# Expert layer: five experts of every other tile on ScalarE, deviations by logarithm and exponential

**Profile.** One profiled execution on the slowest core, in us unless ns is written; L12 is line 12 of the kernel. 1 busy time (PEld: TensorE's weight loads), 2 busy tenths in 40 slices (PEclk: granted clock), 3 DMA queues, 4 the chain that ended last, 5 costly groups with the idle time before them and its releaser, 6 DMA issues. The chain is left out here.

```text
span 5193.4 us, 136697 instructions
## 1 busy us (share of the span) xinstructions
PE 4847.4 (93%) x38519; PEld 3622.6 (70%) x38519; DVE 3936.1 (76%) x9088; ACT 3769.2 (73%) x8417; POOL 3416.4 (66%) x6649
## 2 busy tenths in 40 slices
PE   4999999999999999999999999996999999999998
PEld 3677677777677777777777777674777777777776
DVE  4666667766667667676677666675899999999999
ACT  2777777777777777777777677775778788777887
POOL 5455555555555555564565555554899989989998
PEclk9999999999999999999999999998999999999999
DMA  2666676666676676666666666666112112112112
GB/s 75 159 167 160 155 171 157 162 168 153 160 168 160 163 169 162 161 159 161 163 158 163 164 157 157 167 161 177 50 67 68 67 67 72 67 67 69 66 67 68
DMA packets 343448, 681.83 MB, mean 131 GB/s; under 512 B 70188, under 2 KB 109352, under 8 KB 342632
## 3 DMA queue, kind: packets, MB, share of 16 engines
q1 hardware_dynamic: 334832, 670.38, 50.9%
q10 hardware_dynamic: 7800, 2.01, 0.2%
HBM read 174.66 MB, written 108.53 MB: 55 GB/s over the span
## 5 line engine op out<-in xcount | busy, mean ns | idle before, releaser
L684 DVE TENSOR_REDUCE neg_max<-ps_s 128x4 f32<-128x1024 f32 x975 | 1189.6, 1220 | 550.2 <-PE ps_s L385 542.8
L530 ACT ACTIVATE prob<-ps_t 128x1024 f32<-128x1024 f32 x972 | 995.1, 1024 | 491.3 <-PE ps_t L401 485.4
L422 PE MATMUL ps_o<-prob,v_sb 128*32 128x256 f32 x7776 | 1027.9, 385 | 15.9 <-ACT prob L530 15.8
L1291 ACT ACTIVATE scaled<-ps_y,gate 128x128 f32<-128x128 f32 x3072 | 887.0, 388 | 114.6 <-PE ps_y L1233 101.5
L1408 DVE SCALAR_TENSOR_TENSOR part<-ps_y,gate,part 128x128 f32<-128x128 f32 x2304 | 790.1, 343 | 35.7
L401 PE MATMUL ps_t<-st 97*128 97x256 f32 x3888 | 664.5, 293 | 42.7 <-DMA st<-max_rows 42.5
L385 PE MATMUL ps_s<-st 96*128 96x256 f32 x3900 | 663.8, 293 | 30.0 <-DVE neg_max L684 21.1
L422 PE MATMUL ps_r<-prob,ones 128*32 128x256 f32 x5184 | 685.3, 385 | 0.0
L401 PEld LDWEIGHTS ps_t<-st 97*128 97x128 f32 x3888 | 546.1, 190 | 177.5 <-DMA st<-max_rows 82.6
L666 DVE SCALAR_TENSOR_TENSOR nat<-ps_w,qk_bias,nat 128x512 fp32r<-128x512 f32 x492 | 366.6, 745 | 371.3 <-ACT nat L569 371.3
L1233 PE MATMUL ps_y<-e_hi,t_hi 128*128 128x512 f32 x1536 | 555.3, 443 | 90.0 <-DVE part L1408 61.6
(11 more groups left out here) (174 smaller groups left out, 11544.0 us busy)
## 6 DMA issues: line engine op xcount, KB each, us to landing
st<-nat SPq DMA_DIRECT2D x1312, 192.0 KB, 4.0
st<-nat SPq DMA_DIRECT2D x1312, 96.0 KB, 3.3
t_in<-mixed SPq DMA_DIRECT2D x105, 512.0 KB, 3.7
out_dram<-t_out SPq DMA_DIRECT2D x192, 256.0 KB, 2.2
y<-in_x_dram SPq DMA_DIRECT2D x152, 256.0 KB, 2.8
acc<-in_x_dram SPq DMA_DIRECT2D x148, 256.0 KB, 3.1
mixed<-acc SPq DMA_DIRECT2D x111, 256.0 KB, 2.6
mixed<-acc SPq DMA_DIRECT2D x185, 128.0 KB, 2.4
```

Of the source, the lines that this page charges most:

```text
L422: mm = pe.matmul(bank[first:first + HD, cols], left, prob[:, h, half * SEQ:(half + 1) * SEQ], start=(half == 0), stop=(half == 1), tile_po ...
L530: act.activation(prob[:, 2 * pair:2 * pair + 2, :].rearrange("p h s -> p (h s)"), ps_t[:], ACT.Exp, scale=SCALE).then_inc(exp_done, 1)
L684: dve.tensor_reduce(neg_max[:, k % 2, 4 * pair:4 * pair + 4], ps_s[:].rearrange("p (a t) -> p a t", a=4), AX.X, ALU.max, negate=True).then ...
L1291: last = act.activation(scaled[:, p, slot % 2, e - ON_DVE, :], ps_y[y][1][:, (e - ON_DVE) * D:(e - ON_DVE + 1) * D], ACT.Copy, scale=gate[ ...
```

**Old kernel.**

- time, median of 3 (lowest, highest): 5185.71 us (5179.82, 5201.26)
- profiled execution, its time: 5195.2 us
- profiled execution, its span: 5193.4 us
- busy over the span: TensorE, DVE, ScalarE, GpSimd: 93%, 76%, 73%, 66%
- DVE in the last 12 of 40 slices, tenths: 999999999999
- GpSimd in the last 12 of 40 slices, tenths: 989989989998
- weighing on ScalarE (line 1291), 128x128 x3072, busy: 887.0 us
- weighing on DVE (line 1408), 128x128 x2304, busy, mean: 790.1 us, 343 ns
- an add of 128x512 on GpSimd in the attention stage (line 901), mean: 1225 ns
- chain that ended last: GpSimd, issue, DVE, TensorE: 11%, 8%, 5%, 4% of the span

**Computes.**

```python
def _ln_t(v, eps=1e-5):
    m = jnp.mean(v, axis=-1, keepdims=True)
    s = jnp.var(v, axis=-1, keepdims=True)
    return (v - m) / jnp.sqrt(s + eps)

router_probs = jax.nn.softmax(x @ router_w + router_b, axis=-1)
top_p, top_i = jax.lax.top_k(router_probs, K)              # K = 2
top_p = top_p / jnp.sum(top_p, axis=-1, keepdims=True)
expert_out = jnp.einsum('bnd,edc->bnec', x, expert_w) + expert_b
gathered = jnp.take_along_axis(expert_out, top_i[..., None], axis=2)
out = jnp.einsum('bnk,bnkc->bnc', top_p, gathered)
...
t = t + _L0_ffn_ref(_ln_t(t), router_w, router_b, expert_w, expert_b)
```

**Change tried.** ScalarE also weighs expert 3 of every odd tile. It does so one tile later, between two of the products of the tile that follows, into a buffer of its own (`fifth`), and GpSimd adds it with an operation of 128x128. DVE weighs three experts of odd tiles and four of even ones. The inverse deviation of a batch, until now a power on GpSimd, becomes exp(-0.5 ln(variance)): GpSimd computes the variance, ScalarE a logarithm and an exponential, and GpSimd then the shift. Statistics and variances come two slots earlier. TensorE waits for the fifth product before it writes into that bank again. The helper for the variances now returns its last instruction, which changes nothing in the attention stage.

```diff
-STATS_LEAD, VARIANCES_LEAD, SCALES_LEAD, NORM_LEAD = 53, 45, 43, 40
+STATS_LEAD, VARIANCES_LEAD, RSTD_LEAD, SHIFTS_LEAD, NORM_LEAD = 55, 47, 45, 43, 40
+
+SCALE_STEPS = 7
...
+MOE_STEPS_A_TURN = RING * (TILES * 3 // 2 + SCALE_STEPS)
+
+
+def on_dve(slot):
+
+    return ON_DVE - slot % 2
...
+        fifth = sb("fifth", [TILE, PAIRS, D])
...
 
                     wait(pe, dve_read[y], before)
                     wait(pe, act_read[y], before)
+                    if slot % 2 == 0 and slot > 2 or slot == 0:
+                        wait(pe, fifth_scaled, TILES * RING // 2 * turn + (slot - 2) // 2 + (slot == 0))
+                    elif slot == 2:
+                        wait(pe, fifth_scaled, TILES * RING // 2 * turn)
...
+                def scales(turn, b):
+                    act.wait_ge(var_ready, RING * turn + b + 1)
+                    act.activation(ln_var[:], stat_tmp[:, 1, :], ACT.Ln).then_inc(ln_ready, 1)
+                    act.wait_ge(ln_ready, RING * turn + b + 1)
+                    act.activation(t_scale[:, b % 2, 0, :], ln_var[:], ACT.Exp, scale=-0.5).then_inc(rstd_ready, 1)
...
                     for e in range(ON_DVE, E):
+                        if e == FIFTH_BEFORE and slot % 2 == 0 and slot > 0:
+                            weigh_fifth(turn, slot - 1)
                         last = act.activation(scaled[:, p, slot % 2, e - ON_DVE, :],
                                               ps_y[y][1][:, (e - ON_DVE) * D:(e - ON_DVE + 1) * D], ACT.Copy,
                                               scale=gate[:, slot // MANY, slot % MANY, e:e + 1])
                     last.then_inc(act_read[y], 1)
+                    if slot == TILES * RING - 1:
+                        weigh_fifth(turn, slot)
+
+                def weigh_fifth(turn, slot):
+
+                    y, uses = y_bank(turn, slot)
+                    p, before = pair(turn, slot)
+                    act.wait_ge(dve_read[y], uses + 1)
+                    act.activation(fifth[:, p, :], ps_y[y][0][:, (ON_DVE - 1) * D:ON_DVE * D], ACT.Copy,
+                                   scale=gate[:, slot // MANY, slot % MANY, ON_DVE - 1:ON_DVE]).then_inc(fifth_scaled, 1)
...
                 def jobs(turn, slot):
+                    b = batch_at(slot, RSTD_LEAD)
+                    if b is not None:
+                        scales(turn, b)
...
-                        before = part[:, p, t % 2, e - 1, :]
-                        dve.wait_ge(sum_step, (ON_DVE - 1) * n + e)
+                        before = part[:, p, t % 2, e + t % 2 - 1, :]
+                        dve.wait_ge(sum_step, STEPS_A_PAIR * (TILES * RING // 2 * turn + slot // 2)
+                                    + (ON_DVE - 1) * (t % 2) + e)
                     ins = dve.scalar_tensor_tensor(
-                        out=part[:, p, t % 2, e, :], in0=ps_y[y][0][:, e * D:(e + 1) * D],
+                        out=part[:, p, t % 2, e + t % 2, :], in0=ps_y[y][0][:, e * D:(e + 1) * D],
                         scalar=gate[:, b // GROUP, slot % MANY, e:e + 1], in1=before, op0=ALU.mult, op1=ALU.add)
-                    if e < ON_DVE - 1:
+                    if e < on_dve(slot) - 1:
                         ins.then_inc(sum_step, 1)
                     else:
                         ins.then_inc(dve_read[y], 1)
...
                         for e in range(ON_DVE):
-                            weigh(turn, slot, e)
+                            if e < on_dve(slot):
+                                weigh(turn, slot, e)
...
                 def batch_variances(turn, b):
                     pool.wait_ge(counted, TILES * (RING * turn + b + 1))
                     wait(pool, scale_ready, RING * turn + b)
-                    variances(pool, done, settle, counts[:, b % 2, :, :], stat, D, EPS_TOKEN)
-
-                def batch_scales(turn, b):
-                    rstd(pool, done, settle, stat, t_scale[:, b % 2, 0, :], t_scale[:, b % 2, 1, :], minus_half[:],
-                         CONSTANT).then_inc(scale_ready, 1)
+                    variances(pool, done, settle, counts[:, b % 2, :, :], stat, D, EPS_TOKEN).then_inc(var_ready, 1)
+
+                def batch_shifts(turn, b):
+                    total, _, spread = stat
+                    pool.wait_ge(rstd_ready, RING * turn + b + 1)
+                    done(pool.tensor_tensor(spread, total, t_scale[:, b % 2, 0, :], ALU.mult))
+                    settle(True)
+                    pool.tensor_scalar(t_scale[:, b % 2, 1, :], spread, -0.5, CONSTANT, ALU.mult, ALU.add
+                                       ).then_inc(scale_ready, 1)
 
                 def scales(turn, slot):
                     b = batch_at(slot, VARIANCES_LEAD)
                     if b is not None:
                         batch_variances(turn, b)
-                    b = batch_at(slot, SCALES_LEAD)
+                    b = batch_at(slot, SHIFTS_LEAD)
                     if b is not None:
-                        batch_scales(turn, b)
+                        batch_shifts(turn, b)
...
+                def add_fifth(turn, slot, paired):
+                    p, _ = pair(turn, slot)
+                    pool.wait_ge(moe_step, paired)
+                    pool.wait_ge(fifth_scaled, TILES * RING // 2 * turn + slot // 2 + 1)
+                    done(pool.tensor_tensor(scaled[:, p, 1, 1, :], scaled[:, p, 1, 1, :], fifth[:, p, :], ALU.add))
+                    return steps_so_far()
...
                     for slot in range(0, TILES * RING, 2):
                         paired = add_pairs(turn, slot)
                         scales(turn, slot + 1)
+                        paired = add_fifth(turn, slot, paired)
                         halved = add_halves(turn, slot, paired)
                         add_dve_part(turn, slot, halved)
```

More of the change, by code:

```diff
@@ L137, in variances @@
     settle(True)
-    done(pool.tensor_scalar(diff, diff, 0.25, eps, ALU.mult, ALU.add))
+    return pool.tensor_scalar(diff, diff, 0.25, eps, ALU.mult, ALU.add)
 def rstd(pool, done, settle, tmp, scale_out, shift_out, minus_half, more=0.0):
@@ L861, in normalise_rows @@
                     t = [row_tmp[:, i, :] for i in range(5)]
-                    variances(pool, done, settle, row_stats[:, par, :, :], t[0:3], W, EPS_ROW)
+                    done(variances(pool, done, settle, row_stats[:, par, :, :], t[0:3], W, EPS_ROW))
                     rstd(pool, done, settle, t[0:3], t[3], t[4], minus_half[:]).then_inc(row_ready, 1)
@@ L875, in pixel_scales @@
                     t = [pix_tmp[:, i, :] for i in range(3)]
-                    variances(pool, done, settle, pix_stats[:, par, :, :], t, C, EPS_PIX)
+                    done(variances(pool, done, settle, pix_stats[:, par, :, :], t, C, EPS_PIX))
                     rstd(pool, done, settle, t, pix_scale[:, par, 0, :], pix_scale[:, par, 1, :],
@@ L967 @@
 ON_DVE = 4
+STEPS_A_PAIR = 5
+FIFTH_BEFORE = 6
 AUX = 2
@@ L988 @@
 GAP_LEAD = 8
-STATS_LEAD, VARIANCES_LEAD, SCALES_LEAD, NORM_LEAD = 53, 45, 43, 40
+STATS_LEAD, VARIANCES_LEAD, RSTD_LEAD, SHIFTS_LEAD, NORM_LEAD = 55, 47, 45, 43, 40
+SCALE_STEPS = 7
 FIRST = -STATS_LEAD
 LOADS_AHEAD = 9
-MOE_STEPS_A_TURN = RING * (TILES + RSTD_STEPS)
+MOE_STEPS_A_TURN = RING * (TILES * 3 // 2 + SCALE_STEPS)
+def on_dve(slot):
+    return ON_DVE - slot % 2
 def batch_at(slot, lead):
@@ L1051, in experts @@
         number = sb("number", [TILE, MANY, E])
-        minus_half = sb("minus_half2", [TILE, TILES])
+        ln_var = sb("ln_var", [TILE, TILES])
         counts = sb("counts", [TILE, 2, TILES, 6])
@@ L1083, in _ @@
                 pool.memset(ident[:], 0.0).then_inc(set_const, 1)
-                pool.memset(minus_half[:], -0.5).then_inc(set_const, 1)
                 pool.memset(ones[:], 1.0).then_inc(set_const, 1)
-                pool.wait_ge(set_const, 3)
+                pool.wait_ge(set_const, 2)
                 pool.affine_select(out=ident[:], in_=ident[:], compare_op=ALU.not_equal, fill=1.0, base=0,
@@ L1094, in _ @@
             def _(pe):
-                pe.wait_ge(set_const, 3)
+                pe.wait_ge(set_const, 2)
                 pe.wait_ge(set_in, 16 * 4)
@@ L1104, in _ @@
                 dve.wait_ge(set_in, 16 * 4)
-                dve.wait_ge(set_const, 5)
+                dve.wait_ge(set_const, 4)
                 dve.wait_ge(summed_up, 1)
@@ L1128, in experts @@
         counted = sem("counted")
+        var_ready = sem("var_ready")
+        ln_ready = sem("ln_ready")
+        rstd_ready = sem("rstd_ready")
         scale_ready = sem("scale_ready")
@@ L1137, in experts @@
         dve_read = [sem(f"dve_read{i}") for i in range(YBANKS)]
+        fifth_scaled = sem("fifth_scaled")
         act_read = [sem(f"act_read{i}") for i in range(YBANKS)]
@@ L1515, in _ @@
                         scales(turn, slot + 1)
+                        paired = add_fifth(turn, slot, paired)
                         halved = add_halves(turn, slot, paired)
                         add_dve_part(turn, slot, halved)
```

(2 more changed lines are left out.)

**Predicted.** The prediction took GpSimd as the full engine that sets the pace: 0.4 us more a batch, 38 us in 96 batches, less 10 us for shorter adds, gave 5215 us, slightly slower, with a range of 5175 to 5245.

**Effect.** New time over old: 1.0083, so slower.

| | before | after |
|---|---|---|
| time, median | 5192.24 us (4 runs) | 5234.06 us (4 runs, 5230.31 to 5238.79) |
| ratio | | 1.0083, 95% interval 1.0064 to 1.0101 |
| span of the profiled execution | 5193.4 us | 5228.5 us |
| GpSimd in the last 12 of 40 slices, tenths | 989989989998 | 888888888888 |
| DVE in the last 12 of 40 slices, tenths | 999999999999 | 888888888888 |

The changed kernel is slower by 42 us. (The median of before has one run more than in the table ahead of the prediction.)

The account below looks back on a forecast made before the run.

Parts of the forecast that it names:

- the one engine that sets the pace: Expert stage: GpSimd was taken as full and pacing the kernel; the rival, DVE sets the pace, gave about 5125 us.
- DVE loses 1.4 us a batch: Expert stage: DVE gives up four weighings a batch of 343 ns each and is then clearly below the pace.
- ScalarE takes the work and fits: Expert stage: ScalarE takes four weighings a batch, about 0.29 us each, and two small activations; it is idle a fifth of the time.
- GpSimd loses a power: Expert stage: the power of 1649 ns and a gap leave GpSimd, 1.7 us a batch.
- GpSimd gains four adds: Expert stage: four adds of 128x128, about 455 ns each with a gap of 70 ns, cost GpSimd 2.1 us a batch.
- the net: Expert stage: GpSimd's added work less the power is 0.4 us a batch longer, 38 us over 96 batches.
- Less work on DVE shortens GpSimd's adds: Expert stage: GpSimd's adds may shorten a little when DVE works less, an estimated 10 us off.
- The sum: Whole kernel: 38 us longer on GpSimd against 10 us off, predicted as 5215 us.
- The round trip: Expert stage: variance on GpSimd, logarithm and exponential on ScalarE, shift on GpSimd; leaves little slack but should mostly hide.
- the late fifth: Expert stage: the fifth product, weighed late on ScalarE, leaves little slack but should mostly hide.

**Why the prediction was right, and where its size was off.**

I forecast 5215 us, 0.56% slower; the kernel took 5234.06 us, 0.83% slower.

The main cause of the measured outcome is that GpSimd was full, and the change gives it more than it takes away. GpSimd was named rightly from the profile before: although DVE is the busier engine there (345.14 us of 360 against 327.76), GpSimd's idle time is only the gaps behind its own results. The runs show it from both sides. The changed kernel with GpSimd's add of the fifth product left out took 5172.00 us, 1.09% less by the ratios to the kernel before. With the fifth product but the power still on GpSimd, it took 5404.38 us, 217 us more than before, or 2.26 us for each of the 96 batches. Taking GpSimd as the one engine that sets the pace was too simple, though: DVE stood beside it, just as full.

- DVE loses 1.4 us a batch, and as GpSimd sets the pace this brings nothing by itself: right. In the kernel before, with that work left out of DVE and nothing else changed, the time was 5188.26 us against 5185.54.
- ScalarE takes the work and fits: right. With one more activation in every odd tile the changed kernel took 5232.10 us.
- GpSimd loses a power, 1.7 us a batch: right, 1649 ns and a gap of 7.1/91 = 78 ns. Between the kernel with the power and the fifth product, 5404.38 us, and the changed kernel, 5234.06 us, lie 1.8 us a batch.
- GpSimd gains four adds of 455 ns and gaps of 70 ns, 2.1 us a batch: the add was well sized, 460 ns, but the gap was not, and this is the term that missed most. It was 35.2/355 = 99 ns: where no other work lies between, the add waits 0.16 us for the add of 128x512 that it builds on. Four adds with their gaps are 2.24 us, so the net is 0.51 us and not 0.4: 49 us in 96 batches and not 38.
- Less work on DVE shortens GpSimd's adds by 10 us: half of that came. The adds of 128x512 went from 1313 to 1307 ns and those of 128x256 from 741 to 733: 4 x 14 ns x 96 = 5 us. DVE's load alone does not explain the 1225 ns that such an add took in the attention stage.
- The sum: with the gaps as measured and 5 us off it is 49 - 5 = 44 us, against 42 measured. The interval of the ratio, 1.0064 to 1.0101, is 33 to 52 us, and small changes of other gaps are left out, so that the agreement to 2 us is partly luck.
- The round trip and the late fifth mostly hide: right for the round trip, as a kernel that has it, without the fifth product and with expert 3 of odd tiles left out of DVE, took 5087.70 us. The late fifth hides only behind GpSimd. That kernel with the late fifth weighed on ScalarE, but not added, took 5172.00 us, 84 us more.

What I had not seen is that the two halves hang together. The logarithm and exponential alone, without the fifth product, are slower than before too, 5211.12 us, since DVE is then the full engine and some of its operations have got longer. Only with GpSimd and DVE both relieved does the kernel get faster, by 100 us. The change relieves both, and then spends it: the late fifth product takes 84 us of the 100 back, and GpSimd's add of it the rest and more, 62 us.

**What to carry to other kernels.**

Two engines can be full at once, and then taking work off either may bring nothing (here 0 and 26 us more, against 100 us less for both); before paying for a transfer, take each engine's work away by itself, and then both. An engine that adds dependent results can be full at 89% busy, as here: sum its instructions and gaps over a period and compare with the period. Work taken from one engine often leaves a small piece behind, here an add, and what counts is where that piece lands.

**What the runs showed of the hardware.**

DVE's operations with both operands in SBUF are stretched by GpSimd's adds, up to the whole length of one. One of 128x128 took about 280 ns when free, and 1331 ns (median) in a kernel where it began just behind an add of 128x512, itself 1290 ns long; one of 128x16 with two SBUF operands took 165 ns on average before and 558 ns in the changed kernel. Multiply-adds with one operand in PSUM took 341 to 343 ns in every kernel, and DVE's reductions to 128x16, with one operand in SBUF, 270 to 278 ns. GpSimd's adds hardly varied, 1259 to 1355 ns for 128x512 in the changed kernel. A power on 128x8 took GpSimd 1649 ns, while most other operations of that size took it some 200 ns, and a logarithm and an exponential took ScalarE 210 and 209 ns.
